# A gated attention block with an FFN gate: attention products ahead of the FFN's, the gate applied last, and a new start

## Chip, cores and metric

One core of a Trainium2 chip. The metric is the device time of one execution in microseconds (us); three runs of the kernel before gave 322.11 (median), 321.78 and 322.24. The profiled execution is a run of its own: 323.19 us, with a span of 321.5 us from its first to its last instruction.

## The reference, cut to what matters

```python
# B=8 batches, T=512 rows, C=256 columns, F=1024 hidden columns of the FFN
xn = layernorm(x)                                  # no weights
q, k, v = (gelu(xn @ W1n + b1n) @ W2n + b2n for n in "qkv")
scores  = tril(q @ k.T / sqrt(C * T))              # masked by product, no softmax
o       = layernorm(scores @ v) * ln_w + ln_b
W1q, W2q = quantise(W1), quantise(W2)              # to -1, 0, 1, threshold from mean |W|
y       = silu(relu(xn @ W1q.T + b1) @ W2q.T + b2)
out     = x + o * y
```

## The kernel before, in words

All data is fp32. TensorE takes each operand split in two parts, `hi` (rounded to fp32r) and `lo` (the rest), and sums three products (hi.hi, lo.hi, hi.lo) of them; for the ternary FFN weights two products are enough. ScalarE (ACT) makes the `hi` parts, VectorE (DVE) the `lo` parts as a difference. Each engine has one instruction stream written out by hand, in order; semaphores join them. There is no scheduler.

A batch is one pass through 32 "fills" of the eight PSUM banks. Fill n lies in bank n mod 8 and waits (`claim`) until fill n - 8 has been read. In the order of TensorE (`batch` in the PE block) they are:

- `L1`, 6 fills: first layer of q, k and v; ACT applies gelu twice (`g_hi`, and in place in the bank), DVE makes `g_lo`.
- `F1`, 8 fills: first FFN layer; ACT applies relu twice (`r_hi`, and in place), DVE makes `r_lo` and counts `r_split`.
- `K` (the z product with the weights of q and k folded into one matrix), `V` (v), `D` (a column term `d`).
- `Y0`: second FFN layer of row tiles 0 and 1. It waits for all eight `r_split`.
- `S`, 4 fills: scores; DVE scales and masks them (`s_scale`), ACT makes `s_hi`, DVE makes `s_lo`. On DVE the order is s_scale 0, s_scale 1, s_lo 0, s_scale 2, s_lo 1, s_scale 3, s_lo 2, s_lo 3.
- `Y1`: second FFN layer of row tiles 2 and 3.
- `O`, 4 fills: scores times v; ACT takes the mean square, POOL (GpSimd) the power to -1/2 (`o_rstd`).

The gate (silu of `y` times `ln_w`) is made on DVE before `O` is read, and POOL adds its `ln_b` part to `x_all` (`offset`). POOL also normalises the transposed x of the next batch (`xT_normalise`, four operations of 128x512, after a round trip of the mean and rstd through DRAM that SP issues in `spread_x_norm`), makes `v_lo`, and takes the power for x (`x_rstd_of`).

Before batch 0: the weights of k and q are folded on TensorE (`fold_weights`, `fold_biases`), x of batch 0 is transposed there, mean |W| of the FFN weights is summed on ACT (`abs_sum_of`), and both weights are quantised on DVE (`quantise`, 128x1024 pieces, two operations each).

Of the kernel before, what the change touches and what calls it, by code (L numbers as in the profile page):

```python
# [4 lines left out]
FP32 = mybir.dt.float32  # L5
# [31 lines left out]
def gated_block(nc, x, x_t, x_norm_rows, w_qkv, w1t, w2t, cols, rows, out):  # L37
# [13 lines left out]
    with ctx:  # L51
# [3 lines left out]
        def sem(name):  # L55
# [8 lines left out]
        eps = sb("eps", [P, 1])  # L64
# [90 lines left out]
        last_gb_made, s3_scaled, s3_made, s3_gated = (  # L155
            sem("last_gb_made"), sem("s3_scaled"), sem("s3_made"), sem("s3_gated"))
        silu_made, gw_made, last_gb_part, gb_part, gb_made = (
            sem("silu_made"), sem("gw_made"), sem("last_gb_part"), sem("gb_part"), sem("gb_made"))
# [5 lines left out]
        STAGES = ((AT_L1, 6, g_split, 6, 0), (AT_F1, FT, r_split, FT, 0), (AT_K, 2, z_split, 2, 0),  # L164
                  (AT_V, 2, v_read, 2, 0), (AT_D, 1, d_read, TT, TT - 1), (AT_Y0, 1, y_read, 3, 0),
                  (AT_S, TT, s_read, TT, 0), (AT_Y1, 2, y_read, 3, 1),
                  (AT_O, TT, o_read, TT, 0))
# [12 lines left out]
        def _(sp):  # L180
# [3 lines left out]
            def load_square(n):  # L184
# [3 lines left out]
            load_square(3)  # L188
            load_square(4)
            load_square(0)  # L190
            load_square(1)
            sp.dma_start(raw1.rearrange("p (k f) -> p k f", k=CK),
                         w1t.rearrange("(k p) f -> p k f", p=P)).then_inc(raw1_loaded, 16)
            load_square(2)
            sp.dma_start(raw2.rearrange("p (f c) -> p f c", f=FT),
                         w2t.rearrange("(f p) c -> p f c", p=P)).then_inc(raw2_loaded, 16)
            load_square(5)
            for b in range(1, RAW1):
                if b > 1:
                    sp.wait_ge(x_loaded, 16 * b - 16)  # L200
                load_x(b)
# [4 lines left out]
            def spread_x_norm(b):  # L206

                sp.wait_ge(x_rstd_made, b + 1)
# [7 lines left out]
            spread_x_norm(1)  # L216

            sp.wait_ge(w1_quantized, 2)
            sp.wait_ge(w2_quantized, 2)
# [22 lines left out]
        def _(pool):  # L242
# [3 lines left out]
            nc.gpsimd.memset(eps[:], EPS).then_inc(consts_made, 1)  # L246
# [9 lines left out]
            def x_rstd_of(b):  # L256

                pool.wait_ge(x_var_made, b + 1)
# [3 lines left out]
            x_rstd_of(0)  # L262
# [11 lines left out]

            def xT_normalise(b):
# [9 lines left out]
            def batch(i, last=False):  # L285
# [6 lines left out]

                def offset(t, tiles, n, gate):

                    part = slice(t, t + tiles)
                    pool.wait_ge(*gate)
                    nc.gpsimd.tensor_tensor(y[:, part], y[:, part], row[:, ROW_LNB:ROW_LNB + 1].broadcast_to((P, tiles, C)),  # L297
                                            ALU.mult).then_inc(gb_part, 1)
                    pool.wait_ge(gb_part, 2 * i + n)
                    nc.gpsimd.tensor_tensor(x_all[:, i, part], x_all[:, i, part], y[:, part],  # L300
                                            ALU.add).then_inc(gb_made, 1)
# [14 lines left out]
            batch(0)  # L316
# [5 lines left out]
        def _(act):  # L322
            act.dma_start(x_all[:, 0, 2:4], x[0, 2 * P:T].rearrange("(t p) c -> p t c", p=P)).then_inc(x0_loaded[1], 16)
            act.dma_start(col[:], cols).then_inc(cols_loaded, 16)

# [4 lines left out]
            def abs_sum_of(n, raw, loaded):  # L330
                act.wait_ge(loaded, 16)
                if n:
                    act.wait_ge(abs_summed, n)
                nc.scalar.activation(abs_out, raw, ACT.Abs, accum_out=abs_sum[:, n:n + 1]).then_inc(abs_summed, 1)  # L334

            def v_shifts():

                act.wait_ge(qkv_loaded[5], 16)
                act.wait_ge(rows_loaded, 16)
                for k, src in enumerate([raw_qkv[:, 5, 0], raw_qkv[:, 5, 1], row[:, ROW_B2V]]):  # L340
# [9 lines left out]
            weight_hi(0, 0)  # L350
# [6 lines left out]
            nc.scalar.copy(w["hi"][:, 3].rearrange("p k c -> p (k c)"), bank[6][:]).then_inc(fold_hi_made, 1)  # L357
            abs_sum_of(0, raw1, raw1_loaded)
            weight_hi(2, 2)
            act.wait_ge(cols_loaded, 16)  # L360

            def batch(i, first=False, last=False):
                for m in range(6):
                    act.wait_ge(l1_summed, 6 * i + m + 1)
                    b1 = col[:, COL_B1 + m:COL_B1 + m + 1]
                    pre = bank[(AT_L1 + m) % BANKS]
                    nc.scalar.activation(g["hi"][:, m], pre[:], ACT.Gelu, bias=b1)  # L367
                    nc.scalar.activation(pre[:], pre[:], ACT.Gelu, bias=b1).then_inc(l1_whole, 1)  # L368
                    if first and m == 2:
                        abs_sum_of(1, raw2, raw2_loaded)  # L370
                        v_shifts()
                for f in range(FT):
                    act.wait_ge(f1_summed, 8 * i + f + 1)
                    if first and f == 0:
                        act.wait_ge(abs_summed, 2)
# [4 lines left out]
                if first:  # L380
                    act.wait_ge(fold_read, 1)
                for k in range(CK):
                    act.wait_ge(z_summed, 2 * i + k + 1)
                    nc.scalar.activation(z["hi"][:, k], bank[(AT_K + k) % BANKS][:], ACT.Identity,
                                         bias=z_bias[:, k:k + 1]).then_inc(z_hi_made, 1)
                if not last:
                    xT_hi(i + 1)
                act.wait_ge(v_read, 2 * i + 2)
# [29 lines left out]
                if last:  # L418
                    silu(3, 1, 3 * i + 3)
# [448 lines left out]
```

## Time and profile before

| what | value |
|---|---|
| runs, median (lowest to highest) | 322.11 us (321.78 to 322.24) |
| profiled execution, its span | 323.19 us, 321.5 us |
| mean granted TensorE clock | 0.982 |
| TensorE (PE) matmul busy | 309.9 us, 96% |
| VectorE (DVE), ScalarE (ACT), GpSimd (POOL) busy | 75%, 72%, 40% |
| chain that ended last | PE 90%, DVE 5%, ACT 2% |

Busy shares are means over the whole span; a stage can be bound by another engine than the span. Matmuls overlap, so a product's pace is the distance from its start to the start of the next. In the timeline views a row is: start in us from the span's start, duration, engine, line, operation, output<-inputs, size, count, and in brackets the idle time of the engine just before it with what ended it.

### The profile page before, as it was taken

What the parts mean: (1) busy time and instruction counts of PE and PEld (TensorE: products, weight loads), DVE (VectorE), ACT (ScalarE), POOL (GpSimd) and SP (SyncE); (2) the same over time, 40 slices, a digit from 0 to 9 for tenths busy, and PEclk for the clock granted to TensorE, in tenths of its full rate; (3) what the DMA queues carried; (4) which work ended last, traced back from release to release, by engine and by line L of the source; (5) the groups of instructions that cost most, each with busy time, mean ns of one, the idle gap of its engine ahead of it and who ended that gap; (6) DMA issues with size and microseconds to landing.
All of it is one profiled execution on the core that took longest, in us unless ns stands there. A gap on an engine that the chain in (4) does not pass through costs nothing.

```text
span 321.5 us, 5759 instructions
## 1 busy us (share of the span) xinstructions
PE 309.9 (96%) x1850; PEld 274.8 (85%) x1850; DVE 241.9 (75%) x556; ACT 230.0 (72%) x424; POOL 129.1 (40%) x106
## 2 busy tenths in 40 slices
PE   7997799999999999999999999999999999999993
PEld 6884599888998899888998899988998889988993
DVE  3599867797768877697777887597777977577677
ACT  2899454898549973899549983699638985499542
POOL 2024643535263552617244442817335352610213
PEclk9799599999999999999999999999999999999998
DMA  7943540320004200230003100050003100010001
GB/s 250 371 135 97 187 143 0 131 68 0 3 0 131 65 0 0 66 130 0 0 0 131 66 0 0 11 174 11 0 0 131 66 0 0 0 65 3 0 2 66
DMA packets 15771, 20.10 MB, mean 63 GB/s; under 512 B 1936, under 2 KB 12688, under 8 KB 15760
## 3 DMA queue, kind: packets, MB, share of 16 engines
q1 hardware_dynamic: 15056, 19.04, 17.9%
q10 hardware_dynamic: 704, 0.93, 0.8%
q8 instruction: 6, 0.10, 0.1%
q14 instruction: 5, 0.04, 0.0%
HBM read 15.74 MB, written 4.22 MB: 62 GB/s over the span
## 4 chain that ended last, share of the span: by engine, by line
PE 90%; DVE 5%; ACT 2%; issue 1%; POOL 0%; DVEq 0%; POOLq 0%; ACTq 0%
PE bank L715 88%; PE bank L707 1%; DVE w2q L504 1%; ACT bank L368 1%; DVE gw L585 1%; ACT r_lo L334 1%; ACT g_hi L367 1%; DVE s L501 0%; DVE s_lo L615 0%; DVE x_stats L455 0%; PE bank L700 0%; ACT o_square L341 0%; DVE s L605 0%; DVE x_all L640 0%; DVE gw L632 0%
## 5 line engine op out<-in xcount | busy, mean ns | idle before, releaser
L558 DVE TENSOR_TENSOR r_lo<-bank,r_hi 128x512 fp32r<-128x512 f32 x64 | 42.5, 688 | 16.9 <-ACT bank L379 16.9
L378 ACT ACTIVATE r_hi<-bank,col 128x512 fp32r<-128x512 f32 x64 | 48.1, 752 | 0.0
L379 ACT ACTIVATE bank<-bank,col 128x512 f32<-128x512 f32 x64 | 46.8, 731 | 0.0
L297 POOL TENSOR_TENSOR y<-y,row 128x512 f32<-128x512 f32 x15 | 19.5, 1301 | 55.4 <-DVE gw L585 55.4
L715 PE MATMUL bank<-xT_lo,w1q 128*128 128x512 f32 x128 | 40.3, 396 | 0.0
L715 PE MATMUL bank<-xT_hi,w1q 128*128 128x512 f32 x128 | 40.2, 394 | 0.0
L290 POOL TENSOR_TENSOR v_lo<-v,v_hi 128x1024 fp32r<-128x1024 f32 x8 | 19.2, 2402 | 49.2 <-ACT v_hi L389 49.2
L281 POOL TENSOR_TENSOR y<-y,xn 128x512 f32<-128x512 f32 x14 | 23.2, 1655 | 37.5 <-DMA xn<-x_norm_rows 37.5
L393 ACT ACTIVATE y<-y 128x512 f32<-128x512 f32 (+1 forms) x17 | 10.3, 607 | 37.4 <-DVE y L576 37.4
L715 PE MATMUL bank<-w2q,r_lo 128*128 128x256 f32 x256 | 35.8, 281 | 0.0
L367 ACT ACTIVATE g_hi<-bank,col 128x512 fp32r<-128x512 f32 x48 | 33.2, 692 | 3.0 <-PE bank L715 2.9
L715 PE MATMUL bank<-w2q,r_hi 128*128 128x256 f32 x256 | 35.3, 279 | 0.0
L715 PEld LDWEIGHTS bank<-w2q,r_lo 128*128 128x128 f32 x256 | 33.0, 188 | 0.7
L715 PEld LDWEIGHTS bank<-w2q,r_hi 128*128 128x128 f32 x256 | 32.4, 188 | 0.0
L529 DVE TENSOR_TENSOR g_lo<-bank,g_hi 128x512 fp32r<-128x512 f32 x48 | 31.1, 684 | 1.1 <-ACT bank L368 1.1
L368 ACT ACTIVATE bank<-bank,col 128x512 f32<-128x512 f32 x48 | 31.8, 662 | 0.0
L715 PE MATMUL bank<-xT_hi,w_hi 128*128 128x512 f32 x96 | 30.9, 403 | 0.0
L715 PE MATMUL bank<-xT_lo,w_hi 128*128 128x512 f32 x96 | 30.8, 402 | 0.0
L715 PE MATMUL bank<-xT_hi,w_lo 128*128 128x512 f32 x96 | 30.6, 400 | 0.0
L715 PEld LDWEIGHTS bank<-xT_lo,w1q 128*128 128x128 f32 x128 | 23.8, 187 | 6.2 <-DVE neg_thr L491 0.5
L715 PEld LDWEIGHTS bank<-xT_hi,w1q 128*128 128x128 f32 x128 | 24.0, 187 | 5.9
L399 ACT CAST s_hi<-s 128x512 fp32r<-128x512 f32 (+3 forms) x32 | 14.7, 460 | 17.4 <-DVE s L608 14.9
(123 smaller groups left out, 702.6 us busy)
## 6 DMA issues: line engine op xcount, KB each, us to landing
out<-x_all SPq DMA_DIRECT2D x15, 256.0 KB, 2.5
x_all<-in_x SPq DMA_DIRECT2D x7, 512.0 KB, 3.4
y<-in_x_t SPq DMA_DIRECT2D x7, 512.0 KB, 3.3
xn<-x_norm_rows SPq DMA_DIRECT2D x7, 512.0 KB, 3.6
x_all<-in_w1t SPq DMA_DIRECT2D x1, 1024.0 KB, 7.4
x_all<-in_w2t SPq DMA_DIRECT2D x1, 1024.0 KB, 12.1
row<-in_rows ACTq DMA_DIRECT2D x1, 512.0 KB, 6.4
x_all<-in_x SPq DMA_DIRECT2D x1, 256.0 KB, 3.2
```

The source lines that it names most:

```text
L281: nc.gpsimd.tensor_tensor(half, half, x_mean_all, ALU.subtract).then_inc(xT_centred, 1)
L290: nc.gpsimd.tensor_tensor(v["lo"][:], v32[:], v["hi"][:].bitcast(FP32), ALU.subtract).then_inc(v_split, 1)
L297: nc.gpsimd.tensor_tensor(y[:, part], y[:, part], row[:, ROW_LNB:ROW_LNB + 1].broadcast_to((P, tiles, C)), ALU.mult).then_inc(gb_part, 1)
L367: nc.scalar.activation(g["hi"][:, m], pre[:], ACT.Gelu, bias=b1)
L368: nc.scalar.activation(pre[:], pre[:], ACT.Gelu, bias=b1).then_inc(l1_whole, 1)
L378: nc.scalar.activation(r["hi"][:, f], pre[:], ACT.Relu, bias=b1)
L379: nc.scalar.activation(pre[:], pre[:], ACT.Relu, bias=b1).then_inc(f1_whole, 1)
L393: nc.scalar.activation(y[:, t:t + tiles], y[:, t:t + tiles], ACT.Silu).then_inc(silu_made, 1)
L399: nc.scalar.copy(s["hi"][:, at], s32[:, at]).then_inc(s_hi_made, 1)
L529: nc.vector.tensor_tensor(g["lo"][:, m], bank[(AT_L1 + m) % BANKS][:], g["hi"][:, m].bitcast(FP32), ALU.subtract).then_inc(g_split, 1)
L558: nc.vector.tensor_tensor(r["lo"][:, f], bank[(AT_F1 + f) % BANKS][:], r["hi"][:, f].bitcast(FP32), ALU.subtract).then_inc(r_split, 1)
L715: last = nc.tensor.matmul(dst, a, b, start=(n == 0), stop=(n == len(pairs) - 1))
```

## The change

The order on TensorE becomes L1 (k's halves first, then q's, then v's), K, V, D, S, F1, O, Y0, Y1. ACT and DVE follow: the relus and `r_lo` come after the scores' `s_hi` and `s_lo`; `xT_hi` and `xT_lo` of the next batch come behind them. `silu`, the gate and the sum with x come last in the batch: DVE reads `O` with rstd and `ln_w` into `gw`, POOL adds `ln_b` to it in two operations (before it had four), and two DVE operations multiply by `y` and add to `x_all`. SP loads the next transposed x only after both stores of the batch before. The last batch uses the same order.

The start is laid out anew: x statistics in two halves; the bias product of q as a 257th column of the folded weights and the rest of the bias products behind the fourth L1 fill; q's W1 split on POOL; the gelu table loaded first; other load order; W1 quantised on DVE in two pieces, one among the `g_lo` and one between `d` and the scores; W2 quantised half on DVE (`quantise2`, behind the third `r_lo`) and half on POOL (`quantise_rest`).

```diff
-AT_L1, AT_F1, AT_K, AT_V, AT_D, AT_Y0, AT_S, AT_Y1, AT_O = 0, 6, 14, 16, 18, 19, 20, 24, 28
-AT_NONE = (26, 27)
+AT_L1, AT_K, AT_V, AT_D, AT_S, AT_F1, AT_O, AT_Y0, AT_Y1 = 0, 6, 8, 10, 11, 15, 23, 27, 28
+AT_NONE = (30, 31)
+ORDER = (2, 3, 0, 1, 4, 5)
...
@@ SP, per batch
-                sp.wait_ge(gb_made, 2 * i)
-                load_xT(i + 1)
                 store(i - 1, 0, 2, 2 * i - 1)
                 store(i - 1, 2, 2, 2 * i)
+                load_xT(i + 1)
                 spread_x_norm(i + 1)
...
@@ POOL
+            pool.wait_ge(xn_made, TT)
+            pool.wait_ge(qkv_loaded[0], 16)
+            nc.gpsimd.tensor_copy(w["hi"][:, 0], raw_qkv[:, 0]).then_inc(wq_hi_made, 1)
+            pool.wait_ge(wq_hi_made, 1)
+            nc.gpsimd.tensor_tensor(w["lo"][:, 0], raw_qkv[:, 0], w["hi"][:, 0].bitcast(FP32),
+                                    ALU.subtract).then_inc(wq_split, 1)
...
+            def quantise_rest():
+                rest = slice(FT // 2, FT)
+                pool.wait_ge(thr_made, 4)
+                nc.gpsimd.tensor_scalar(less, raw2[:, rest], neg_thr[:, 1:2], None, ALU.is_lt).then_inc(less_made, 1)
+                nc.gpsimd.tensor_scalar(w2q[:, rest], raw2[:, rest], thr[:, 1:2], None, ALU.is_gt).then_inc(more_made, 1)
+                pool.wait_ge(less_made, 1)
+                pool.wait_ge(more_made, 1)
+                nc.gpsimd.tensor_tensor(w2q[:, rest], w2q[:, rest].bitcast(FP32), less,
+                                        ALU.subtract).then_inc(w2_rest_quantized, 1)
...
@@ POOL, per batch, behind v_lo
-                offset(0, 2, 1, (gw_made, 2 * i + 1))
-                if not last:
-                    offset(2, 2, 2, (gw_made, 2 * i + 2))
+                if first:
+                    pool.wait_ge(s_split, TT - 1)
+                    pool.wait_ge(v_split, 1)
+                    quantise_rest()
                 o_rstd_of(0)
                 o_rstd_of(1)
+                offset(0)
+                offset(1)
...
@@ ACT, per batch: L1's gelus, z_hi, v_hi, s_hi, then
+                for f in range(FT):
+                    act.wait_ge(f1_summed, 8 * i + f + 1)
...
+                    nc.scalar.activation(r["hi"][:, f], pre[:], ACT.Relu, bias=b1)
+                    nc.scalar.activation(pre[:], pre[:], ACT.Relu, bias=b1).then_inc(f1_whole, 1)
                 if not last:
                     xT_hi(i + 1)
...
@@ DVE, per batch: L1's g_lo, z_lo, v, d, the scores, then
+                for f in range(FT):
+                    if first and f == 3:
+                        dve.wait_ge(s_split, TT)
+                        quantise2()
+                    dve.wait_ge(f1_whole, 8 * i + f + 1)
+                    nc.vector.tensor_tensor(r["lo"][:, f], bank[(AT_F1 + f) % BANKS][:], r["hi"][:, f].bitcast(FP32),
+                                            ALU.subtract).then_inc(r_split, 1)
+                if not last:
+                    xT_lo(i + 1, [xT32[:, k] for k in range(CK)])
+                for t in range(TT):
+                    dve.wait_ge(o_rstd_made, 2 * i + t // 2 + 1)
+                    nc.vector.scalar_tensor_tensor(gw[:, t], bank[(AT_O + t) % BANKS][:, 0:C], o_rstd[:, t:t + 1],
+                                                   row[:, ROW_LNW], ALU.mult, ALU.mult).then_inc(o_read, 1)
...
+                def finish(t, tiles, n):
+                    part = slice(t, t + tiles)
+                    dve.wait_ge(s_made, 2 * i + (1 if t == 0 else 2))
+                    dve.wait_ge(silu_made, 2 * i + n)
+                    nc.vector.tensor_tensor(gw[:, part], gw[:, part], y[:, part], ALU.mult).then_inc(s_gated, 1)
+                    dve.wait_ge(s_gated, 2 * i + n)
+                    nc.vector.tensor_tensor(x_all[:, i, part], x_all[:, i, part], gw[:, part],
+                                            ALU.add).then_inc(out_made, 1)
...
@@ PE, per batch: L1, K, V, D, then
+                if first:
+                    sum_partitions(1, abs2_summed)
                 pe.wait_ge(z_split, 2 * i + 2)
                 for j in range(TT):
+                    if first and j == 1:
+                        pe.wait_ge(thr_made, 4)
                     dst = claim(i, AT_S + j)
...
+                for f in range(FT):
+                    if first and f % (FT // 2) == 0:
+                        pe.wait_ge(w1_quantized, 2 * f // FT + 1)
+                    dst = claim(i, AT_F1 + f)
...
                 pe.wait_ge(v_split, i + 1)
                 for t in range(TT):
...
+                pe.wait_ge(r_split, 8 * i + 8)
+                if first:
+                    pe.wait_ge(w2_quantized, 1)
+                    pe.wait_ge(w2_rest_quantized, 1)
+                ffn_out(i, AT_Y0, (0, 1))
+                ffn_out(i, AT_Y1, (2,))
+                ffn_out(i, AT_Y1 + 1, (3,))
```

## Rows read from the trace of the kernel before

**Rows 1.** Waits of PE: who was waited for, us in total, times, longest.

```profile
PE bank L715 <- DVE r_lo L558: 3.7, 1, 3.7
```

**Rows 2.** Timeline of PE: first rows of a batch's stages (batches 1 and 2, start of 3).

```profile
58.00 0.63 PE L715 MATMUL bank<-xT_hi,w_hi 128*128 128x512 f32 x2
...
103.33 0.62 PE L715 MATMUL bank<-xT_lo,w1q 128*128 128x512 f32 x2
...
110.79 0.63 PE L715 MATMUL bank<-g_hi,w_hi 128*128 128x512 f32 x2
...
116.90 1.11 PE L715 MATMUL bank<-w2q,r_lo 128*128 128x256 f32 x8
...
120.67 0.63 PE L715 MATMUL bank<-g_hi,z_hi 128*128 128x512 f32 x2
...
124.46 1.16 PE L715 MATMUL bank<-w2q,r_lo 128*128 128x256 f32 x8
...
128.28 0.28 PE L715 MATMUL bank<-v_hi,s_hi 128*128 128x256 f32 x1
...
131.84 0.63 PE L715 MATMUL bank<-xT_hi,w_hi 128*128 128x512 f32 x2
```

**Rows 3.** Timeline of ACT, batch 2: first relu and fourth s_hi.

```profile
104.68 0.69 ACT L378 ACTIVATE r_hi<-bank,col 128x512 fp32r<-128x512 f32 x1
...
125.96 0.30 ACT L399 CAST s_hi<-s 128x128 fp32r<-128x128 f32 x1 [0.32 <-DVE s L605]
```

**Rows 4.** Timeline of DVE, batch 2: x statistics, eighth r_lo, first score, first s_lo.

```profile
98.95 1.40 DVE L455 BATCH_NORM_STATS2 x_stats<-x_all 128x6 f32 x4
...
114.05 0.69 DVE L558 TENSOR_TENSOR r_lo<-bank,r_hi 128x512 fp32r<-128x512 f32 x1 [0.46 <-ACT bank L379]
...
122.27 0.35 DVE L605 SCALAR_TENSOR_TENSOR s<-bank,d,causal 128x128 f32<-128x128 f32 x1 [0.70 <-PE bank L715]
...
123.99 0.68 DVE L615 TENSOR_TENSOR s_lo<-s,s_hi 128x512 fp32r<-128x512 f32 x1
```

**Rows 5.** Timeline of all engines near the end: POOL and DVE operations with SBUF inputs.

```profile
313.24 1.28 POOL L300 TENSOR_TENSOR x_all<-x_all,y 128x512 f32<-128x512 f32 x1
...
313.36 1.44 DVE L585 TENSOR_TENSOR gw<-y,row 128x256 f32<-128x256 f32 x1
...
315.39 0.41 DVE L657 TENSOR_TENSOR y<-y,row 128x256 f32<-128x256 f32 x1
```

**Rows 6.** Timeline of POOL, batch 2: x's power, first and last xT operation, v_lo.

```profile
101.24 1.01 POOL L259 TENSOR_TENSOR x_norm<-x_var,neg_half 128x4 f32<-128x4 f32 x1 [3.36 <-DVE x_var L444]
107.81 1.64 POOL L281 TENSOR_TENSOR y<-y,xn 128x512 f32<-128x512 f32 x1 [5.55 <-DMA xn<-x_norm_rows]
...
112.94 1.66 POOL L283 TENSOR_TENSOR y<-y,xn 128x512 f32<-128x512 f32 x1
118.49 2.40 POOL L290 TENSOR_TENSOR v_lo<-v,v_hi 128x1024 fp32r<-128x1024 f32 x1 [3.88 <-ACT v_hi L389]
```

**Rows 7.** Stretches of batch 0: length, busy (count) by engine, granted clock, DMA, GB/s.

```profile
12.50:15.00 2.50, 2.50 (x8) 1.88 (x7) 0.69 (x1) 2.47 (x5) 0.00 (x0) 0.52 1.03 357
...
25.00:26.20 1.20, 0.52 (x3) 0.11 (x1) 0.85 (x2) 1.20 (x3) 1.11 (x2) 1.00 0.85 189
...
36.00:38.00 2.00, 2.00 (x6) 1.52 (x6) 2.00 (x4) 0.67 (x1) 1.92 (x2) 0.50 0.44 157
```

**Rows 8.** Timeline of PE: batch 0's first product, product behind the long wait, end of K.

```profile
11.28 0.71 PE L715 MATMUL bank<-xT_hi,w_hi 128*128 128x512 f32 x2
...
34.33 1.19 PE L715 MATMUL bank<-g_hi,w_hi 128*128 128x512 f32 x2 [3.71 <-DVE r_lo L558]
...
39.59 0.56 PE L715 MATMUL bank<-w_hi,g_hi 128*128 128x256 f32 x2
```

**Rows 9.** Timeline of DVE, batch 0: second operation of a quantising pair.

```profile
16.92 1.29 DVE L504 SCALAR_TENSOR_TENSOR w1q<-x_all,thr,s 128x1024 fp32r<-128x1024 f32 x1
```

**Rows 10.** Timeline of POOL, batch 0: tensor_scalar operations with a per-partition scalar.

```profile
21.98 1.84 POOL L265 TENSOR_SCALAR raw_qkv<-raw_qkv,v_shift 128x256 f32<-128x256 f32 x2 [14.60 <-ACT o_square L341]
```

More of the change, by code:

```diff
@@ L283, in xT_normalise, with batch @@
                     nc.gpsimd.tensor_tensor(half, half, x_rstd_all, ALU.mult).then_inc(xT_normalised, 1)
-            def batch(i, last=False):
+            def batch(i, first=False, last=False):
                 if not last:
@@ L379, in batch @@
                     nc.scalar.activation(pre[:], pre[:], ACT.Relu, bias=b1).then_inc(f1_whole, 1)
[L380 to L385, printed above, removed]
                 if not last:
                     xT_hi(i + 1)
-                act.wait_ge(v_read, 2 * i + 2)
-                nc.scalar.copy(v["hi"][:], v32[:]).then_inc(v_hi_made, 1)
-                def silu(t, tiles, ready):
-                    act.wait_ge(y_read, ready)
-                    nc.scalar.activation(y[:, t:t + tiles], y[:, t:t + tiles], ACT.Silu).then_inc(silu_made, 1)
-                silu(0, 2, 3 * i + 1)
-                for j in range(TT):
-                    act.wait_ge(s_read, 4 * i + j + 1)
-                    at = slice(S_AT[j], S_AT[j] + S_COLS[j])
-                    nc.scalar.copy(s["hi"][:, at], s32[:, at]).then_inc(s_hi_made, 1)
-                if not last:
-                    silu(2, 2, 3 * i + 3)
-                else:
-                    silu(2, 1, 3 * i + 2)
                 if first:
@@ L416, in batch, with silu @@
                         nc.scalar.activation(o_var[:, half], o_ms[:, half], ACT.Identity,
-                                             bias=eps[:, 0:1]).then_inc(o_var_made, 1)
-                if last:
+                                             bias=eps).then_inc(o_var_made, 1)
+                def silu(t, tiles, ready):
+                    act.wait_ge(y_read, ready)
+                    nc.scalar.activation(y[:, t:t + tiles], y[:, t:t + tiles], ACT.Silu).then_inc(silu_made, 1)
+                silu(0, 2, 3 * i + 1)
+                if not last:
+                    silu(2, 2, 3 * i + 3)
+                else:
+                    silu(2, 1, 3 * i + 2)
                     silu(3, 1, 3 * i + 3)
@@ new lines, in quantise, with quantise1 @@
+            def quantise(raw, quant, n, scratch, done, flagged):
+                nc.vector.tensor_scalar(scratch, raw, neg_thr[:, n:n + 1], None, ALU.is_lt).then_inc(flags_made, 1)
+                dve.wait_ge(flags_made, flagged)
+                nc.vector.scalar_tensor_tensor(quant, raw, thr[:, n:n + 1], scratch,
+                                               ALU.is_gt, ALU.subtract).then_inc(done, 1)
+            def quantise1(h):
+                part = slice(h * (F // 2), (h + 1) * (F // 2))
+                quantise(raw1[:, :, part], w1q[:, :, part], 0, flags.rearrange("p (k f) -> p k f", k=CK),
+                         w1_quantized, h + 1)
@@ L595, in batch @@
                                                    ident[:], ALU.add, ALU.mult, accum_out=d[:, t:t + 1]).then_inc(d_read, 1)
-                if not last:
-                    dve.wait_ge(xT_split, 2 * i + 4)
-                y_bias(AT_Y0, 0, 2, 3 * i + 1)
+                if first:
+                    thresholds(1)
+                    dve.wait_ge(w1_quantized, 1)
+                    quantise1(1)
+                    dve.wait_ge(w1_quantized, 2)
                 dve.wait_ge(d_read, 4 * i + 4)
@@ L753, in ffn_out, with batch @@
                 last.then_inc(y_summed, 1)
-            def batch(i, first=False, last=False):
+            def batch(i, first=False):
                 pe.wait_ge(xT_hi_made, 2 * i + 2)
-                for m in range(6):
-                    if first:
-                        pe.wait_ge(w_split, m // 2 + 1)
-                    dst = claim(i, AT_L1 + m, first)
+                for p, m in enumerate(ORDER):
+                    if first and p % 2 == 0:
+                        pe.wait_ge(*((w_split, 1), (wq_split, 1), (w_split, 2))[p // 2])
+                    if first and p == 5:
+                        pe.wait_ge(bias_read, 1)
+                    dst = claim(i, AT_L1 + p, first)
                     h = slice((m % 2) * P, (m % 2 + 1) * P)
@@ L825, in batch @@
                                                 for a, b in FULL for j in range(t + 1)]).then_inc(o_summed, 1)
-                if last:
-                    ffn_out(i, AT_Y1 + 1, (3,))
-            fold_weights()
-            transpose_x0()
-            fold_biases()
+                pe.wait_ge(r_split, 8 * i + 8)
+                if first:
+                    pe.wait_ge(w2_quantized, 1)
[3 more added lines that the diff above has]
+                ffn_out(i, AT_Y1 + 1, (3,))
+            pe.wait_ge(qkv_loaded[3], 16)
+            pe.wait_ge(qkv_loaded[4], 16)
+            pe.wait_ge(b2q_beside, 1)
+            fold_weights(0)
+            transpose_x0(range(TT))
+            fold_weights(1).then_inc(folded, 1)
             batch(0, first=True)
-            with pe.Fori(1, B - 1) as i:
+            with pe.Fori(1, B) as i:
                 batch(i)
-            batch(B - 1, last=True)
 def kernel(**inputs):
```

406 lines of the change are left out of this document (180 added, 226 removed).

## The prediction, made before the changed kernel ran

> **What bounds the kernel now.** I read the waits of TensorE first, then its timeline, then the timelines of ACT, DVE and POOL in one batch of the steady part. TensorE waits for nobody in the whole span but once in batch 0, 3.7 us [rows 1], and in short waits at the start. Behind batch 0 its batches start at 58.00 and, two periods on, at 131.84 [rows 2], so a batch takes 36.92 us and TensorE is the bound. From the same rows each stage's length is the distance to the next stage's start: L1 8.41 (from 94.92, which is 58.00 + 36.92), F1 7.46, K with V and D 6.11, Y0 3.77, S 3.79, Y1 3.82, O 3.56; together 36.92. The change alters none of these products, only their order, so the steady part can't get shorter. It can only get longer, if one of the other engines is late where it was early. All that can be won lies in batch 0 and the last 5 us: eight ideal periods are 295.4 of the 321.5.
>
> **The relu chain, in each batch.** Y0 needs all eight r_lo. Before, 6.11 us of K, V and D lay between the end of F1 and Y0. Now only O does, 3.56 us. In the new order the starts, counted from the batch's first product, are K 8.41, S 14.52, F1 18.31, O 25.77, Y0 29.33. ACT takes the relus two to a fill, and its first relu to the end of the eighth r_lo took from 104.68 [rows 3] to 114.05 + 0.69 [rows 4], 10.06 us. This is slower than TensorE's 7.46. Before, ACT began them 1.35 us after F1 began. Now they stand behind the four s_hi. The fourth s_hi began 5.29 us after S [rows 2, 3] and lasts 0.30, so ACT is free for the first relu at 14.52 + 5.29 + 0.26 = 20.07. The eighth r_lo ends at 30.13, and with 0.1 of hand-over Y0 starts at 30.3 instead of 29.33: **0.94 us of waiting per batch**, even if nothing else is late. Even an ACT without any s_hi could not start before F1's first fill is done at 19.4, which leaves 0.3. This is the floor of the cost, and it is paid in seven steady batches.
>
> **What lies beside it.** POOL's place in the batch moves with it. The last gate of the batch before (y bias 0.4, silu 0.6, two operations of 128x512 of 0.68 as in rows 4, behind the last product) ends some 2.7 us into the batch. The x statistics, 2.2 us with their small operations, follow at once, so x's power starts at 5.0; it was at 101.24 - 94.92 = 6.3 [rows 4, 6]. From there to the first xT operation were 6.57 us (101.24 to 107.81: the power itself, two transfers and their issue), which SP repeats behind a load of x that now starts later; I leave it as it is. So xT_normalise runs from 11.6 for 6.8 us (107.81 to 112.94 + 1.66 [rows 6]), to 18.4, and v_lo, ready since 16.1, for 2.4 behind it, to 20.8. Before, POOL was done with v_lo 0.2 us into S [rows 2, 6]. Now S on DVE is at 16.1 to 20.4 (first score 1.60 after S's start [rows 2, 4]), and lies right on POOL's work.
>
> Does that cost something? The rows near the end say yes [rows 5]: a DVE operation with both inputs in SBUF, 128x256, began at 313.36 while POOL worked from 313.24 to 314.52 on SBUF operands, and took 1.44 us, until 0.28 behind POOL's end; one of the same shape and kind took 0.41 with POOL free. It was blocked for POOL's whole instruction, while r_lo, with one input in PSUM, kept 0.69 beside POOL's xT operation [rows 4, 6]. The s_lo are of the first kind. The Trainium skill states this as a rule (SBUF — State Buffer, section Who interferes with whom): a Vector instruction with two SBUF inputs contends with a GpSimd instruction that reads SBUF, and whoever starts first holds the shared pair for the whole instruction. The trace agrees, with 1.44 against 0.41; by the rule tensor_scalar and copies from SBUF could be blocked too, which no row here shows.
>
> Worked out for a steady batch: s_lo 0 wants to start 1.72 behind the first score [rows 4], at 17.84; POOL's fourth xT operation holds it to 18.4, so it ends at 18.95. v_lo starts then and runs to 21.34. The third score is scaled to 19.4; s_lo 1 then waits for 21.34 and ends near 21.8. Score 3 stands behind it on DVE, s_hi 3 behind that, and all relus behind s_hi 3. The first relu is at 22.3 instead of 20.07, the eighth r_lo ends at 32.4, and Y0 starts at 32.5: **3.2 us of waiting per batch** in six batches. If the transfers are 0.6 late or v_lo goes ahead of s_lo 0, it is 3.8; if no lock exists, 0.94. I take 3.2, by the blocked row [rows 5]. The last batch has no xT work, v_lo is over at 18.5, and s_lo 0 is 0.6 late: 1.5 us there.
>
> The clock: the wait of 3.71 us was followed by half speed (granted 0.50, 1.2 GHz [rows 7]), twelve 128x512 products in 39.59 - 34.33 = 5.26 us [rows 8] against 2.80 at 2.4 GHz, so 2.46 us lost; the stretch with 0.68 us of idle kept 1.00 [rows 7]; and at 12.5 the clock fell to 0.52 though TensorE had not stood still, only run one-column bias products and transposes. A wait of 3.2 is near the first. Bounds are nothing and six times 2.46 = 14.8. I take four of six, 9.8 us.
>
> **Batch 0.** The first product was at 11.28 [rows 8]. Statistics in halves, a bias product of q inside the folded weights (257th column) and the rest of the bias products later bring it to about 10.2: -1.1 us, and the clock may stay up at 12.5, which would save up to 1.5. The early wait of 3.71 with its clock (6.2 together) goes. In its place come several. K's second half waits for the threshold, V for g_lo 4 and 5, which stand on DVE behind a quantising pair (some 2 us; the longer operation 1.29 [rows 9]): estimated idle 0.9 and 2.0, V at 25.7. Then `quantise1(1)` stands between d and the scores, and runs beside POOL's xT operations, so that its two operations, if they block like the gate [rows 5], take 4.7 instead of 2.0; scores start on DVE at 32.4 to 35.4. The relus start at 37.9 to 40. `quantise2` stands before the fourth r_lo, and POOL's `quantise_rest` beside it: a tensor_scalar of 128x256 took 0.92 on POOL [rows 10], so 128x1024 some 3.6, two of these and a difference near 2.4, 9.7 us from about 38 to 48 or later. DVE's pair blocks with it in the bad case. So Y0 starts between 48.1 and 55.1. With 7.6 of Y and up to 2.4 of slow clock, batch 0 ends between 56 and 65, where it ended at 58.00. Everything moved here (loads of w2q in rows of 257, x 1 ahead of the FFN weights, the rows of constants behind W1k's split) lands before its user or within this bound. I take 61.
>
> **The end.** Before, the last product started its successor's slot at 58.00 + 7 x 36.92 = 316.44, and the span ended 5.06 later. Now the last y tile waits on DVE behind two `finish`, by my count until 0.9 behind the last product; then bias, silu, product, sum of about 0.4 each and the store of 2.2: 4.9. So -0.1. The trimmed POOL `offset` (two operations of 1.3 less) and the missing gate product of DVE are worth nothing: neither engine bounds a batch at that place, the last products of Y cover them.
>
> **Sum**, in the profiled execution's terms: 61 + 6 x (36.92 + 3.17) + 9.8 + (36.92 + 1.5) + 4.9 = 354.7 of span against 321.5. The profiled execution took 323.19 and the median is 322.11, 0.6 above the span; so **355 us**, 10% slower.
>
> **Rivals.**
> (a) Only the relu chain costs: no blocking of s_lo, and 0.94 doesn't touch the clock. For it: only one shape shows the block [rows 5], and the s_lo write another type. 57 + 7 x 37.86 + 4.9 + 0.6 = 328. Chance 0.15.
> (b) Blocking, but waits of 3.2 leave the clock up: 355 - 9.8 = 345, with batch 0 at 61. Speaks for it that 3.2 is less than 3.71. Chance 0.22.
> (c) Faster: batch 0 is laid out so well that it pays for the rest. Its best is 10.2 + 36.9 = 47, and then with (a) the time is 47 + 265.0 + 4.9 + 0.6 = 317.5. It decides below a batch-0 end of 51 and only with waits of 0.94 or less. Against it stand the quantising pairs before g_lo 4 and before the scores. Chance 0.06.
> (d) Waits of 3.8, the clock down every time, and batch 0 at 65: 65 + 6 x 43.2 + 38.4 + 5.5 = 368, more if V also waits in each batch (g_lo 5 is ready only 0.1 to 0.2 before V wants it). Chance 0.1.
> The forecast itself, 349 to 362, has 0.46; no change in time 0.01.
>
> A measurement tells 0.2% from nothing here. From the cases: faster 0.06, same 0.01, slower 0.93. The range leaves out (c), most of (a) and the far end of (d): 330 to 368.
>
> **What the profile of the changed kernel would show.** Among TensorE's waits one for DVE's r_lo, about eight times, 3 us each, right before Y0. DVE's s_lo of 128x384 with some 2 us instead of 0.55 while POOL's v_lo runs. Granted clock under 1 in the stretch behind these waits, and a mean below 0.98. A period near 42. If the waits are there and the s_lo are not long, (a) is right. If Y0 starts without a wait, my relu chain is wrong: then either ACT began the relus before the s_hi were over, or the r_lo ended earlier than counted.

## The result and the profile after

The changed kernel takes 349.28 us (median of 5 runs, 348.64 to 354.27) against 321.96 for the kernel before on the same chip (5 runs, 321.29 to 322.24). The ratio is 1.086, 95% interval 1.082 to 1.090: 8.6% slower. The prediction was 355, with a range of 330 to 368. The profiled execution was the slowest of the five (354.27, span 352.5; the spans of the others were 346.9 to 351.5), and two stray executions of other runs, 505.13 at a granted clock of 0.56 in experiment 8 and 1053.8 of the kernel before beside experiments 1 to 4, are left out.

The first view is the profile page of the changed kernel: its busy times, and the chain that ended last by engine.

```profile
PE 318.9 (90%) x1842; PEld 281.9 (80%) x1842; DVE 259.5 (74%) x542; ACT 228.1 (65%) x426; POOL 125.1 (35%) x98
...
PE 70%; ACT 16%; DVE 8%; DMA 4%; issue 1%; SPq 0%; ACTq 0%; DVEq 0%
```

ACT and DVE now hold 24% of the chain between them. The waits of TensorE (who was waited for, us in total, times, longest) say where:

```profile
PE bank L724 <- DVE r_lo L648: 22.7, 12, 3.0
PE bank L716 <- POOL causal L256: 2.2, 1, 2.2
PE bank L724 <- issue: 1.7, 1, 1.7
PE bank L724 <- DVE g_lo L567: 1.4, 1, 1.4
```

Before, one wait of 3.7 us for r_lo stood there [rows 1]. Now there are 12, 22.7 us in total. Its timeline shows their place, with the idle time in brackets:

```profile
92.42 1.17 PE L724 MATMUL bank<-w2q,r_lo 128*128 128x256 f32 x8 [3.01 <-DVE r_lo L648]
...
133.84 1.44 PE L724 MATMUL bank<-w2q,r_lo 128*128 128x256 f32 x8 [2.60 <-DVE r_lo L648]
...
299.37 2.07 PE L724 MATMUL bank<-w2q,r_lo 128*128 128x256 f32 x8 [2.99 <-DVE r_lo L648]
...
340.32 1.17 PE L724 MATMUL bank<-w2q,r_lo 128*128 128x256 f32 x8 [1.32 <-DVE r_lo L648]
```

The place is the first product of Y0, once in each batch. In between stand three more of 2.68, 3.01 and 2.70. The other five lie in batch 0, one before each of the four row tiles of O and one, 1.45, before Y0; together they are 4.4 us. Batch 3 began at 142.84. There the chain that leads to the wait reads as follows, first on POOL, then ACT, then DVE:

```profile
154.54 1.61 POOL L305 TENSOR_TENSOR y<-y,xn 128x512 f32<-128x512 f32 x1 [5.43 <-DMA xn<-x_norm_rows]
...
159.62 1.64 POOL L307 TENSOR_TENSOR y<-y,xn 128x512 f32<-128x512 f32 x1
161.21 2.87 POOL L314 TENSOR_TENSOR v_lo<-v,v_hi 128x1024 fp32r<-128x1024 f32 x1
```

```profile
164.79 0.30 ACT L418 CAST s_hi<-s 128x128 fp32r<-128x128 f32 x1 [2.02 <-DVE s L625]
165.00 0.69 ACT L425 ACTIVATE r_hi<-bank,col 128x512 fp32r<-128x512 f32 x1
```

```profile
160.91 0.90 DVE L635 TENSOR_TENSOR s_lo<-s,s_hi 128x512 fp32r<-128x512 f32 x1
...
162.26 2.24 DVE L635 TENSOR_TENSOR s_lo<-s,s_hi 128x384 fp32r<-128x384 f32 x1
164.42 0.34 DVE L625 SCALAR_TENSOR_TENSOR s<-bank,d,causal 128x128 f32<-128x128 f32 x1
...
174.37 0.69 DVE L648 TENSOR_TENSOR r_lo<-bank,r_hi 128x512 fp32r<-128x512 f32 x1 [0.47 <-ACT bank L426]
```

The second s_lo, s_lo 1 (128x384), began at 162.26, while POOL's v_lo ran from 161.21 to 164.08, and ended only at 164.50. The fourth score stands behind it on DVE (164.42), its s_hi on ACT behind the score (164.79), and the first relu behind s_hi (165.00, 22.16 into the batch). The eighth r_lo ends at 175.06, 32.22 into the batch. The groups of DVE give the mean over all batches (count, total us, mean ns of one):

```profile
L635 DVE TENSOR_TENSOR s_lo<-s,s_hi 128x512 fp32r<-128x512 f32 x8 | 12.9, 1616 | 0.0
L635 DVE TENSOR_TENSOR s_lo<-s,s_hi 128x384 fp32r<-128x384 f32 x8 | 12.1, 1516 | 0.0
```

Before, one of 128x512 took 0.68 [rows 4], and one of 128x384 0.55 (DVE's timeline of the kernel before):

```profile
125.11 0.55 DVE L615 TENSOR_TENSOR s_lo<-s,s_hi 128x384 fp32r<-128x384 f32 x1
```

Which s_lo is held differs from batch to batch. In batches 2, 3, 5 and 6 it is s_lo 1, which took 2.23 to 2.25. In batch 4 v_lo began just before s_lo 0, which took 2.94, and s_lo 1 kept 0.54. In batch 1 the xT operations were late and ran beside both, which took 2.04 and 1.53, and v_lo beside the third.

The clock is read in stretches (length, busy and count of PE, PEld, DVE, ACT, POOL, granted clock, DMA, GB/s). The first four follow one another around the wait of batch 1; the last is the Y stage of batch 6.

```profile
88.00:92.40 4.40, 1.41 (x12) 1.21 (x11) 2.88 (x5) 4.40 (x10) 0.00 (x0) 1.00 0.01 2
92.40:94.00 1.60, 1.58 (x12) 1.58 (x13) 1.09 (x2) 1.57 (x9) 0.23 (x1) 0.90 0.04 10
94.00:97.00 3.00, 3.00 (x16) 3.00 (x15) 1.75 (x4) 2.00 (x5) 2.64 (x4) 0.50 0.00 0
97.00:101.50 4.50, 4.50 (x40) 4.50 (x39) 2.17 (x4) 0.63 (x1) 1.02 (x1) 0.99 0.00 0
299.40:309.50 10.10, 10.10 (x64) 10.10 (x65) 4.92 (x10) 4.14 (x13) 3.88 (x4) 0.71 0.00 1
```

The granted clock is 1.00 in the stretch that holds the wait, 0.90 in the next, then 0.50 (1.2 GHz) for 3 us, and 0.99 again in the fourth. The 64 products of Y then take 9.14, 9.00, 8.99, 8.86, 8.73 and 10.17 us in batches 1 to 6. Before, they took 3.77 + 3.82 = 7.59 [rows 2].

In batch 0 DVE's and POOL's timelines show the same kind of collision, and one pair of operations where it is missing:

```profile
32.22 1.63 DVE L523 TENSOR_SCALAR s<-x_all,neg_thr 128x1024 f32<-128x1024 f32 x1
33.89 2.54 DVE L525 SCALAR_TENSOR_TENSOR w1q<-x_all,thr,s 128x1024 fp32r<-128x1024 f32 x1
...
46.55 0.75 DVE L523 TENSOR_SCALAR s<-x_all,neg_thr 128x1024 f32<-128x1024 f32 x1
47.34 1.28 DVE L525 SCALAR_TENSOR_TENSOR w2q<-x_all,thr,s 128x1024 fp32r<-128x1024 f32 x1
```

```profile
31.64 1.65 POOL L307 TENSOR_TENSOR y<-y,xn 128x512 f32<-128x512 f32 x1
33.27 2.07 POOL L305 TENSOR_TENSOR y<-y,xn 128x512 f32<-128x512 f32 x1
35.42 2.55 POOL L307 TENSOR_TENSOR y<-y,xn 128x512 f32<-128x512 f32 x1
...
45.50 2.86 POOL L293 TENSOR_SCALAR w2q<-x_all,thr 128x1024 fp32r<-128x1024 f32 x1
```

The pair of W1 took 4.2 us beside tensor_tensor operations of POOL. The pair of W2 took its plain 2.0, although POOL's tensor_scalar ran beside all but the last 0.26 us of it.

### The profile page after: what moved, and what is told of

Read it like the earlier page. It is cut to its first block, busy times and chain, and to the rows that moved or that the text cites. A ratio compares the mean times of both kernels' runs of the same rounds, so it can differ in the third digit from the quotient of the medians.

```text
span 352.5 us, 5679 instructions
## 1 busy us (share of the span) xinstructions
PE 318.9 (90%) x1842; PEld 281.9 (80%) x1842; DVE 259.5 (74%) x542; ACT 228.1 (65%) x426; POOL 125.1 (35%) x98
## 4 chain that ended last, share of the span: by engine, by line
PE 70%; ACT 16%; DVE 8%; DMA 4%; issue 1%; SPq 0%; ACTq 0%; DVEq 0%
PE bank L724 70%; ACT bank L426 7%; ACT r_hi L425 7%; DMA row<-in_rows 2%; DMA raw_qkv<-in_W1k 2%; DVE r_lo L648 2%; DVE s_lo L635 1%; DVE w1q L525 1%; DVE g_lo L567 1%; DVE s L523 1%; ACT r_lo L360 1%; DVE s L625 1%; DVE gw L670 0%; DVE s L628 0%; ACT o_square L375 0%
## 5 line engine op out<-in xcount | busy, mean ns | idle before, releaser
L648 DVE TENSOR_TENSOR r_lo<-bank,r_hi 128x512 fp32r<-128x512 f32 x64 | 44.0, 691 | 29.5 <-ACT bank L426 29.3
L724 PE MATMUL bank<-w2q,r_lo 128*128 128x256 f32 x256 | 41.2, 311 | 19.8 <-DVE r_lo L648 19.8
L724 PEld LDWEIGHTS bank<-w2q,r_lo 128*128 128x128 f32 x256 | 37.3, 219 | 21.3 <-DVE r_lo L648 21.3
L425 ACT ACTIVATE r_hi<-bank,col 128x512 fp32r<-128x512 f32 x64 | 46.8, 732 | 0.0
L426 ACT ACTIVATE bank<-bank,col 128x512 f32<-128x512 f32 x64 | 45.4, 710 | 0.0
L324 POOL TENSOR_TENSOR o_rstd<-o_var,neg_half 128x2 f32<-128x2 f32 x16 | 11.2, 699 | 91.5 <-ACT o_var L441 91.5
L724 PE MATMUL bank<-w2q,r_hi 128*128 128x256 f32 x256 | 39.2, 301 | 0.0
L724 PEld LDWEIGHTS bank<-w2q,r_hi 128*128 128x128 f32 x256 | 36.6, 215 | 0.0
L635 DVE TENSOR_TENSOR s_lo<-s,s_hi 128x512 fp32r<-128x512 f32 (+3 forms) x32 | 32.5, 1019 | 0.3
L400 ACT ACTIVATE bank<-bank,col 128x512 f32<-128x512 f32 x48 | 32.3, 673 | 0.0
L314 POOL TENSOR_TENSOR v_lo<-v,v_hi 128x1024 fp32r<-128x1024 f32 x8 | 21.5, 2686 | 20.7 <-ACT v_hi L414 20.7
```

Source lines behind the costliest of these rows:

```text
L314: nc.gpsimd.tensor_tensor(v["lo"][:], v32[:], v["hi"][:].bitcast(FP32), ALU.subtract).then_inc(v_split, 1)
L324: nc.gpsimd.tensor_tensor(o_rstd[:, half], o_var[:, half], neg_half[:, half], ALU.pow).then_inc(o_rstd_made, 1)
L425: nc.scalar.activation(r["hi"][:, f], pre[:], ACT.Relu, bias=b1)
L426: nc.scalar.activation(pre[:], pre[:], ACT.Relu, bias=b1).then_inc(f1_whole, 1)
L635: nc.vector.tensor_tensor(s["lo"][:, at], s32[:, at], s["hi"][:, at].bitcast(FP32), ALU.subtract).then_inc(s_split, 1)
L648: nc.vector.tensor_tensor(r["lo"][:, f], bank[(AT_F1 + f) % BANKS][:], r["hi"][:, f].bitcast(FP32), ALU.subtract).then_inc(r_split, 1)
```

## The experiments

The ratios are to the kernel before on the same chip. That kernel took 322.6 in the first group (the first four) and 322.7 in the second.

**1. Both POOL works behind the s_lo.** In the changed kernel, from batch 1 on, POOL waits for the fourth s_lo before it makes v_lo, and runs the xT operations behind v_lo.

```diff
                     x_rstd_of(i + 1)
-                    xT_normalise(i + 1)
+                    if first:
+                        xT_normalise(i + 1)
                 pool.wait_ge(v_hi_made, i + 1)
+                if not first:
+                    pool.wait_ge(s_split, 4 * i + 4)
...
+                if not (first or last):
+                    xT_normalise(i + 1)
```

> The changed kernel, but in batches 1 to 7 POOL makes v_lo and the xT operations only when all four s_lo are done. Theory (s_lo is held by POOL's instructions on the shared way to SBUF, and the relus stand behind it): s_lo of 128x384 falls from about 2.2 us to 0.55, the wait before Y0 from 2.6-3.0 us to 0.9-1.0, the clock stays at 2.4 GHz there, a batch takes 37.9 us, and the whole about 330 us. Rival (POOL's work beside the scores is only a coincidence, and the relu chain alone makes the wait): waits stay near 3 us and the time at 349. Rival two (the xT operations are then late for the next batch): a new wait of TensorE for xT_hi at the start of a batch.

Measured: 329.6 us, ratio 1.023 (1.018 to 1.027). The mean granted clock of the profiled execution was 0.997 instead of 0.966. The s_lo are short again (groups of DVE), the wait before Y0 is 0.75 (timeline of TensorE), and the clock is full behind it (the Y stages of two batches):

```profile
L640 DVE TENSOR_TENSOR s_lo<-s,s_hi 128x512 fp32r<-128x512 f32 x8 | 6.0, 748 | 0.0
L640 DVE TENSOR_TENSOR s_lo<-s,s_hi 128x384 fp32r<-128x384 f32 x8 | 4.4, 545 | 0.0
```

```profile
126.56 1.19 PE L729 MATMUL bank<-w2q,r_lo 128*128 128x256 f32 x8 [0.75 <-DVE r_lo L653]
```

```profile
126.56:133.94 7.38, 7.38 (x64) 7.38 (x65) 4.91 (x10) 4.19 (x13) 3.92 (x4) 1.00 0.00 0
239.79:247.43 7.64, 7.64 (x65) 7.64 (x65) 5.05 (x10) 4.17 (x13) 3.93 (x4) 1.00 0.00 0
```

What follows: of the 27 us that the change cost, moving two works of POOL, with every product in the changed order, gives back 20. The collision is shown as the cause of these 20, and the loss by the clock goes with it: behind the waits of 0.75 the clock stays full.

**2. v_lo alone behind the s_lo.** Only the wait for `s_split` of experiment 1; the xT operations keep their place.

> The changed kernel, but in batches 1 to 7 v_lo alone waits for the four s_lo; the xT operations stay where they are. Theory: s_lo 0 is still held by the fourth xT operation, some 0.3 to 0.6 us, s_lo 1 is free; wait before Y0 about 1.2 to 1.5 us, clock up, a batch 38.2 to 38.4, the whole about 333 us. If it is the xT operations that cost, the wait stays above 2.5 us and the time above 343.

Measured: 331.95 us, ratio 1.028 (1.024 to 1.033). The first wait before Y0 was 2.35, the later ones 0.74 to 0.89, less than expected. The s_lo of 128x512 took 0.87 in the mean and those of 128x384 0.67. So v_lo carries most of the cost; the xT operations add little, except in batch 1, where they met s_lo 0 (1.28) and s_lo 1 (1.54) and the wait was the one of 2.35. The clock did not fall behind that wait (the Y stage of batch 1):

```profile
89.80:97.44 7.64, 7.64 (x64) 7.64 (x65) 5.05 (x10) 4.17 (x13) 3.93 (x4) 1.00 0.01 2
```

**3. The hi parts first.** In the changed kernel, from batch 1 on, Y0's first row tile takes its eight r_hi products first and waits for each part on its own, instead of for all eight r_lo at once. Only the order of the summation changes.

```diff
+                    for m, (part, f) in enumerate((part, f) for part in ("hi", "lo") for f in range(FT)):
+                        if t == 0 and not first:
+                            pe.wait_ge(f1_whole if part == "hi" else r_split, 8 * i + f + 1)
...
-                pe.wait_ge(r_split, 8 * i + 8)
                 if first:
+                    pe.wait_ge(r_split, 8 * i + 8)
```

> The changed kernel, but Y's products take the hi parts first and, in batches 1 to 7, each product of row tile 0 waits only for its own part. POOL untouched. Theory (the price is the time of the eighth r_lo against its use): 0.94 us of hi products and 0.82 of lo products move in front of the last need, so the wait shrinks by 1.75 us a batch to about 1.3 (1.2 without counting gaps), with little or no slow clock: about 330 us. If the clock still falls at waits of 1.3 us: about 339. Rival (many semaphore waits slow the stream): above 345.

Measured: 333.75 us, ratio 1.034 (1.030 to 1.038), clock 0.998. The relu chain is as late as ever, but the idle time falls into pieces, and new pieces appear in K and V (timeline of TensorE, K, V and Y0 of batch 2):

```profile
104.69 0.72 PE L724 MATMUL bank<-g_hi,w_hi 128*128 128x512 f32 x2 [0.23 <-DVE g_lo L567]
108.14 0.50 PE L724 MATMUL bank<-w_hi,g_hi 128*128 128x256 f32 x2 [0.39 <-DVE g_lo L567]
127.49 0.38 PE L755 MATMUL bank<-w2q,r_hi 128*128 128x256 f32 x1 [0.32 <-ACT bank L426]
128.64 0.39 PE L755 MATMUL bank<-w2q,r_hi 128*128 128x256 f32 x1 [0.77 <-ACT bank L426]
```

From batch 1 on no piece is above 0.8, and the clock stays up. The periods are 38.4 to 39.4. It missed the expected time by nearly 4 us: the end-of-batch work of DVE (the gates and sums behind the relus) is as late as the relus and reaches further into the next batch, in batch 2 to 3.87 after its first product where it was 2.92 in batch 3 of the changed kernel, and g_lo stands behind it. That L1 took 8.8 instead of 8.42 and K 3.45 instead of 2.9 in batches 2 to 5 fits this.

**4. 1 and 3 together.**

> Edits of e1 and e3 together. Theory: the relu chain's 0.94 us fits under the 1.75 us moved in front of it, no wait before Y0, batches of 36.9 us as before the change, the end at about 60 + 7 x 36.92 + 5 = 323.5, and 324 us as a time. So the new order itself would cost nothing, and what is left against the kernel before is batch 0's 1.9 us. Rival: batches stay above 37.5 us because of V waiting for g_lo or of the blocked xT work.

Measured: 323.98 us (10 runs), ratio 1.004 (1.001 to 1.006). From batch 1 on no wait stands before Y0 any more. V waits 0.27 to 0.34 for g_lo in batches 2 to 6, and the periods are 36.6 to 37.2. In the six batches of the steady part all but 0.8 us of the loss is taken back, with the changed order of stages kept. Batch 0 ended at 58.78.

**5. The same collision made in the kernel before.** POOL waits for the first score of its batch, so v_lo runs beside the s_lo, as in the changed kernel.

```diff
                 pool.wait_ge(v_hi_made, i + 1)
+                pool.wait_ge(s_read, 4 * i + 1)
```

> The kernel before; v_lo waits until the first score is scaled, so that POOL works beside the s_lo in every batch. Theory (a lock, and slack decides what it costs): one s_lo of each batch takes 2 to 3 us instead of 0.6, the s_split come some 2.5 us later, but Y1's 3.8 us lie before O, so TensorE does not wait and the time stays at 322. Rival (a block of DVE always shows): 7 or 8 times 2 us, 338.

Measured: 323.75 us (10 runs), ratio 1.004 (1.000 to 1.008). POOL's and DVE's timelines of one batch, and the group:

```profile
158.25 2.39 POOL L291 TENSOR_TENSOR v_lo<-v,v_hi 128x1024 fp32r<-128x1024 f32 x1 [7.61 <-DVE s L609]
...
159.03 2.17 DVE L616 TENSOR_TENSOR s_lo<-s,s_hi 128x512 fp32r<-128x512 f32 x1
```

```profile
L616 DVE TENSOR_TENSOR s_lo<-s,s_hi 128x512 fp32r<-128x512 f32 x8 | 17.7, 2207 | 0.0
```

The operation went from 0.68 [rows 4] to 2.2 us in every batch, and the steady period stayed 36.92: there, Y1 lies between the scores and O, and no relu stands behind them. Only the last batch waited, 0.35 between products of O. One collision per batch costs at most 0.8% in one order (the upper end of the interval), and in the other 17 us with its clock (experiment 2), 20 with the xT operations (experiment 1).

**6. The kernel before, W2 quantised later.** Each of the two quantising pairs of W2 stands behind an r_lo (the second and the fifth) instead of before all.

```diff
-                    quantise(1, raw2, w2q[:].rearrange("p a b -> p (a b)"), w2_quantized)
                 for f in range(FT):
+                    if first and f in (2, 5):
+                        quantise(1, raw2, w2q[:].rearrange("p a b -> p (a b)"), w2_quantized, (f // 4,))
```

> The kernel before; in batch 0 the two quantising pairs of W2 stand behind the second and the fifth r_lo on DVE instead of in front of the first. Theory (the 3.71 us wait of TensorE before K and the half speed behind it come only from r_lo 0 standing behind 4.1 us of quantising): K starts at once at about 30.6, the wait moves to Y0 and is 1.5 to 2 us, and 2.46 us of half speed goes if that wait is short enough to leave the clock up: about 317.5 us; if the clock falls all the same, about 320. Rival (batch 0 is bound by DVE's sum of work, so the wait only moves): 322.

Measured: 321.03 us (12 runs, 318.42 to 323.47), ratio 0.993 (0.989 to 0.997). K starts at once at 30.43, but a wait of 2.69 moved to before Y0, where 1.5 to 2 was expected. One cause is in DVE's timeline: the second pair met POOL's xT operations.

```profile
34.93 1.64 POOL L281 TENSOR_TENSOR y<-y,xn 128x512 f32<-128x512 f32 x1 [5.55 <-DMA xn<-x_norm_rows]
35.01 2.64 DVE L504 SCALAR_TENSOR_TENSOR w2q<-x_all,thr,s 128x1024 fp32r<-128x1024 f32 x1
```

In this profiled execution (319.71) the clock did not fall behind the wait (a stretch within the wait, then Y0's products):

```profile
36.80:39.50 2.70, 0.02 (x1) 0.00 (x0) 2.70 (x5) 0.38 (x1) 2.70 (x2) 1.00 0.09 16
39.51:43.38 3.87, 3.87 (x32) 3.87 (x33) 3.73 (x6) 1.20 (x3) 2.79 (x2) 1.00 0.46 141
```

The twelve executions fall into two groups: five with a mean clock of 0.997 to 1.000 took 318.4 to 319.7, seven with 0.986 to 0.991 took 320.6 to 323.5. It looks as if the clock falls in some executions of this kernel and not in others; this isn't shown, as only one execution left a trace.

**7. The kernel before, half of W2 on POOL.** This takes one idea of the change into the old order: the first half of W2 behind the second r_lo on DVE, the second half by two tensor_scalar and one tensor_tensor operation of POOL ahead of the xT operations.

```diff
                     x_rstd_of(i + 1)
+                    if first:
+                        quantise_rest()
                     xT_normalise(i + 1)
...
+                    if first and f == 2:
+                        quantise(1, raw2, w2q[:].rearrange("p a b -> p (a b)"), w2_quantized, (0,))
```

> The kernel before; in batch 0 the first quantising pair of W2 stands behind the second r_lo, and the second half of W2 is quantised on POOL (the two tensor_scalar and the difference of the changed kernel, 8.2 us there) ahead of the xT operations. Theory: POOL is done at about 37.7, TensorE wants W2 at 36.7, so a wait of about 1 us before Y0: about 317 us. Rival: POOL's later xT operations delay xT_hi, v_hi behind it and so O or the next batch, a wait of 2 to 4 us there: 319 to 321.

Measured: **319.46 us** (9 runs, 318.83 to 320.19), ratio 0.989 (0.986 to 0.993), the lowest median of all. The wait before Y0 is 1.17. The later xT operations delay xT_hi and the scores, so that O waits 0.53 and 0.34; batch 0 ended at 54.27 instead of 58.00 [rows 2]. POOL and DVE again, side by side:

```profile
29.49 2.87 POOL L292 TENSOR_SCALAR v<-x_all,neg_thr 128x1024 f32<-128x1024 f32 x1
30.50 0.75 DVE L515 TENSOR_SCALAR s<-x_all,neg_thr 128x1024 f32<-128x1024 f32 x1
31.29 1.28 DVE L518 SCALAR_TENSOR_TENSOR w2q<-x_all,thr,s 128x1024 fp32r<-128x1024 f32 x1
```

**8. Experiment 4, W1's second half earlier.** `quantise1(1)` stands behind g_lo 5 instead of between d and the scores, so it is over before the xT operations begin.

```diff
                 g_lo(5)
+                if first:
+                    dve.wait_ge(w1_quantized, 1)
+                    quantise1(1)
...
                     thresholds(1)
-                    dve.wait_ge(w1_quantized, 1)
-                    quantise1(1)
-                    dve.wait_ge(w1_quantized, 2)
```

> The kernel e4_both with the second quantising pair of W1 on DVE right behind g_lo 5, before the fourth use of POOL's xT operations, instead of between d and the scores. Theory: it takes 2.0 us there instead of 4.2 beside POOL, the scores of batch 0 are scaled some 4 us earlier, and batch 0 ends 2 to 3 us earlier: 321 to 322 us. Rival: s_lo 0 then falls on an xT operation or v_lo as before and POOL's part of W2, which takes 8.3 us behind the scores, ends no earlier: 324.

Measured: 321.28 us, ratio 0.996 (0.993 to 0.999). Batch 0 ended at 55.56 instead of 58.78. The pair took 0.74 + 1.28 (DVE's timeline), where it took 4.2 in the changed kernel:

```profile
25.85 0.74 DVE L528 TENSOR_SCALAR s<-x_all,neg_thr 128x1024 f32<-128x1024 f32 x1
26.63 1.28 DVE L530 SCALAR_TENSOR_TENSOR w1q<-x_all,thr,s 128x1024 fp32r<-128x1024 f32 x1
```

## Why the prediction was right, term by term

**Direction and mechanism were right.** The prediction named the wait for r_lo right before Y0, its price of 3 us, a blocked s_lo of 128x384 of some 2 us beside v_lo, a mean clock below 0.98, and a period near 42. The profile has 2.60 to 3.01, 2.24 (in four of the six steady batches), 0.966 and 41.1 to 42.8. The price was 355 and the median 349.28, 5.7 less.

**The relu chain.** Y0 was put at 32.5 after the batch's start. It came at 32.56, 32.28, 32.35, 32.63, 32.34 and 32.63. The first relu was put at 22.3 and came at 22.16. The waits themselves, 17.0 us in six batches, are 2.0 less than six times 3.17, because the stages ahead of Y0 took 29.63 instead of 29.33: 0.2 more each in K, V and D together and between the start of O and the wait, and 0.08 less in F1. The floor of 0.94, paid even without a collision, measured 0.75 in experiment 1.

**How the blocking came about.** It was read from one operation of another size and type [rows 5]. The experiments bear it out from both sides: taken away in 1, made anew in 5. The order that was worked out, s_lo 0 before v_lo and s_lo 1 behind it, came in batches 2, 3, 5 and 6. In batch 4 v_lo went ahead of s_lo 0, for which the prediction said a wait of 3.8; it was 3.01. The Trainium skill (SBUF — State Buffer, section Who interferes with whom) says that a Vector instruction with two SBUF inputs contends with a GpSimd instruction that reads SBUF. The trace agrees for s_lo beside v_lo, with 2.24 us against the 0.55 of experiment 1. It doesn't agree for the W2 pair, whose second operation has two SBUF inputs and kept 1.28 beside POOL's tensor_scalar with an SBUF input, in two kernels.

**The clock.** The sum had 9.8 us; the six Y stages lost 1.6, 1.4, 1.4, 1.3, 1.1 and 2.6 against 7.59, 9.4 in all (about 9 to 10.6 against the 7.64 and 7.38 of experiment 1). That the size fits is luck: four waits of six were to cost 2.46 each, and in truth all six cost something, five of them 1.1 to 1.6 and one 2.6. Rival (b), a clock that stays up, didn't come in this kernel, behind waits of 2.60 to 3.01. But the length of the wait alone doesn't decide it: the clock stayed at 1.00 behind 1.32 in the last batch, behind 2.35 in experiment 2 and behind 2.69 in experiment 6, and it fell in batch 0 of experiments 2 and 4, where no wait was above 0.9 (last section). What decides was not tried.

**Batch 0** was put at 61 and ended at 59.86, in part by luck. The first product was put at 10.2 and came at 12.81, and from there batch 0 took 47.05 where 50.8 was forecast; the two misses cancel in part. The first product came at 10.18 to 10.40 in four of the experiments with the same code up to there (2, 3, 4 and 8): there W2k's load landed 4.4 to 5.0 us after its issue, in the profiled execution 6.2, and in experiment 1 5.8, with the first product at 12.41. The W1 pair met the xT operations as predicted (4.2 us where 4.7 was said). The bad case of the W2 pair didn't come, and `quantise_rest` took 8.2 us where 9.7 was estimated: each tensor_scalar 2.9 where 3.6 was scaled up from 128x256 [rows 10].

**The last batch** waited 1.32, predicted 1.5. **The end** took 352.5 less 347.67 (340.32 and 7.35 of Y) = 4.85, predicted 4.9.

**The sum** gives the profiled execution: 59.86 + 249.68 (six batches, predicted 250.3) + 42.96 (last batch and end, predicted 43.3) = 352.5, predicted 354.7. But this was the slowest execution, 5 us slower than the median one, so part of the close fit of the terms is luck. Batch 0 may account for some of the 5 us: in experiments 1 to 4, the same in batch 0 but for the order of a summation in 3 and 4, it ended at 57.47 to 58.78, 1.1 to 2.4 us earlier. The rest stays open, since the faster executions left no trace; their mean clocks, 0.964 to 0.970, lie around the 0.966 of this one, so the clock doesn't explain it.

**What failed were expectations of experiments.** That hi parts first would give 330 (experiment 3) left out that work behind the relus on DVE is due in the next batch. The wait of 1.5 to 2 in experiment 6 left out POOL's xT operations beside the second pair.

## What to carry to other kernels

Where a stage order is changed, follow the work that doesn't move, too: v_lo was harmless beside the old stages and cost 17 us beside the new ones (experiment 2). Ask of each blocked operation what stands behind it in its engine's queue; the same block cost at most 0.8% where no relu stood there (experiment 5). A hole in TensorE's work can be paid a second time by its clock: the six of 2.60 to 3.01 us in the changed kernel were, the single ones of 0.75 in experiment 1 were not. The length alone is no safe sign: holes of 2.35 and 2.69 went without it (experiments 2 and 6), and the same few short ones were followed by it in two executions and not in two others (last section). In the steady batches of experiment 3 several short ones were cheaper than a long one.

## What the runs showed of the hardware that was not expected

POOL's tensor_scalar held up no DVE operation (0.75 and 1.28 beside it), its tensor_tensor did (1.63 and 2.54 for the same two). A DVE tensor_scalar, with one SBUF input, can be the one held up (1.63); the prediction had allowed for that without a row for it. POOL pays as well when DVE's operation began first: v_lo took 2.87 instead of 2.40 [rows 6], and an xT operation 2.55 instead of 1.65. Why the one kind of POOL operation blocks and the other doesn't was not tried.

At full granted clock TensorE has two paces. In experiment 1 the same 64 products took 7.38 us in one batch and 7.64 in another, both at 1.00; F1 took 7.38 behind S in the changed kernel and 7.46 behind L1 before. The cause is open.

Waits of about the same length (2.99 and 3.01) were followed by a loss of 2.6 us in one batch and of 1.3 and 1.6 in two others, and a wait of 2.69 in experiment 6 by none. In batch 0 TensorE stood still before the first three row tiles of O for 0.8 to 0.9, about 0.56 and 0.21 us in each of experiments 1 to 4, on the same work. The clock fell to 0.50 there in experiments 2 and 4 and stayed at 1.00 in 1 and 3. The first row is experiment 4, the second experiment 3:

```profile
48.00:50.00 2.00, 2.00 (x11) 2.00 (x11) 1.38 (x4) 2.00 (x5) 1.09 (x1) 0.50 0.00 0
```

```profile
47.00:50.00 3.00, 1.63 (x12) 1.43 (x12) 2.38 (x5) 3.00 (x6) 1.49 (x1) 1.00 0.00 0
```

So the same program can lose this time in one execution and not in the next. The cause is open.
